# Late routers' exponentials on GpSimd, a lighter start, and 14 mask products in a decoder layer with a mixture of experts

## The chip, the core and the metric

The kernel runs on one core of one Trainium2 chip. The engines are named as in the profile: PE (TensorE), DVE (VectorE), ACT (ScalarE), POOL (GpSimd) and SP (SyncE, which here only issues DMAs). The metric is the device time of one launch in microseconds; lower is better.

## What is computed

One decoder layer over 32 sequences of 128 tokens, width 128, 16 heads of 8, with a context of 120 rows per sequence. It is fp32 at the interface:

```python
x = _layernorm(x + _attn(x, x, x, sa_..., True), ln1_g, ln1_b)
x = _layernorm(x + _attn(x, encoder_output, encoder_output, ca_..., False), ln2_g, ln2_b)
x = _layernorm(x + _moe(x, router_w, router_b, e_w1, e_b1, e_w2, e_b2), ln3_g, ln3_b)

def _moe(x, rw, rb, w1, b1, w2, b2):          # E = 8 experts, K = 2, FF = 512
    router_weights = jax.nn.softmax(xf @ rw + rb, axis=-1)
    topw, topi = jax.lax.top_k(router_weights, K)
    topw = jax.nn.softmax(topw, axis=-1)
    combine = jnp.zeros((T, E), xf.dtype).at[jnp.arange(T)[:, None], topi].add(topw)
    h = jax.nn.gelu(jnp.einsum('td,edf->etf', xf, w1) + b1[:, None, :], approximate=False)
    eo = jnp.einsum('etf,efd->etd', h, w2) + b2[:, None, :]
    out = jnp.einsum('etd,te->td', eo, combine)
```

## The kernel before

The order of everything is written out by hand, in two blocks with a barrier of all engines between them. Every engine has its own program, and semaphores join them.

**Attention** (`attention`) walks 64 units, each one sequence of self (kind 0) or cross attention (kind 1), in slots n = -11 to 66. Unit n has its four score steps u = 0..3 in slot n; the row maxima of unit n + 4 are taken in the same slot, so the first scores are computed at n = -4. A group is 4 sequences. Its source rows are turned, and keys and queries are projected in fp32 and split into three bf16 parts: the first by ACT (`keys_first`, `queries_first`), the rest by DVE (`keys_rest`, `queries_rest`), the second part by ACT, the third by POOL (`keys_third`, `queries_third`). SP stores each part to DRAM (`store_keys`, `store_queries`) and loads them back in head-major form into one of 5 ring buffers (`pack`, `k_pack`, `q_pack`). Two rows of each `k_pack` hold 1.0 (`ones`), by which the row maxima are subtracted in the product. A self unit's score step is one matmul that adds the causal mask (`mask`, 128x512) and four score products of 128 columns; DVE then takes the maxima of the bank (`row_maximum`).

**Routing.** Tokens are routed in four parts: `first_router` (tiles 0-11) and `second_router` (12-19) in attention, `third` (20-27) and `fourth` (28-31) in the mixture. Each one turns x2, computes logits on PE, subtracts the maximum (`shift_logits`, DVE), takes the exponential, chooses the best and the second expert (`choose_best`, `choose_second`, 16 small DVE instructions), counts on PE, computes where rows go (`places`, DVE), and weighs the two (`weigh`, which needs the exponential of the gap between both). `scatter` then stores each tile's rows to `rows_dram`, two indirect DMAs per tile issued by POOL.

**Mixture** (`mixture`) runs 39 blocks of 256 rows: `turn(j+2)`, `up(j+1)`, `down(j)` on PE, Gelu on ACT, `finish` on DVE, and indirect stores of results by POOL. The first 12 blocks (early) hold rows that were stored in attention. Block 12 and later (late) can be loaded only when the rows of the fourth router and the padding rows (`pad`, one 130 KB store per expert by SP, 8 of them, after `last_blocks_needed`) have landed. Exp and Gelu need different tables on ACT, and each change of table is an ACT_TABLE_LOAD. Attention needs Exp alone.

Of the kernel before, what the change touches and what calls it, by code (L numbers as in the profile page):

```python
# [12 lines left out]
GB = 4  # L13
# [12 lines left out]
EPS = 1e-5  # L26
SCORE_SCALE = 1.0 / float(HD) ** 0.5
# [86 lines left out]
class Router:  # L114
# [83 lines left out]

    def exp_gap(self):
# [55 lines left out]
    def places(self, counts):  # L255
# [17 lines left out]
        link(v.tensor_tensor(w8["pos"][:], w8["within"][:], ahead[now][:], ALU.add))  # L273
# [75 lines left out]
def attention(nc, ctx, t, x2_all, banks, tables, rows_dram, counts_early, counts_tab, early_done, shared, keep_sem, closing):  # L349
# [37 lines left out]
    recip = sb("recip", [SQ, 2, H])  # L387
    heads = sb("heads", [SQ, 2, D])
# [21 lines left out]
    first_in, early_in, late_in = sem("first_in"), sem("early_in"), sem("late_in")  # L410
# [28 lines left out]

    block = ctx.enter_context(nc.Block())  # L440
# [16 lines left out]
    first_loads, early_loads, late_loads = [], [], []  # L457
# [5 lines left out]
    for k, p in ((SELF, "sa"), (CROSS, "ca")):  # L463
        into = early_loads if k == SELF else late_loads
        for w, tile in (("wv", wv), ("wo", wo)):
            into.append((tile[k][:], t[f"L0_xattn_{p}_{w}"]))
        into.append((bv[k][:], column(f"L0_xattn_{p}_bv")))
        into.append((bo_rows[k][:], t[f"L0_xattn_{p}_bo"].partition_broadcast(128)))
        late_loads.append((ln_g_rows[k][:], t[f"L0_xattn_ln{k + 1}_g"].partition_broadcast(128)))
        late_loads.append((ln_b_rows[k][:], t[f"L0_xattn_ln{k + 1}_b"].partition_broadcast(128)))  # L470
    for w, tile in (("wk", wk), ("wq", wq)):
        late_loads.append((tile[CROSS][:], t[f"L0_xattn_ca_{w}"]))
    for w, tile in (("bq", bq), ("bk", bk)):
        late_loads.append((tile[CROSS][:], column(f"L0_xattn_ca_{w}")))
    late_loads.append((tables["rw"][:], t["L0_xattn_router_w"]))
    late_loads.append((tables["rb_rows"][:], t["L0_xattn_router_b"].partition_broadcast(128)))
    late_loads.append((ln_g_col[:], column("L0_xattn_ln1_g")))
    late_loads.append((ln_b_col[:], column("L0_xattn_ln1_b")))
    FIRST_LOADS, EARLY_LOADS, LATE_LOADS = (16 * len(x) for x in (first_loads, early_loads, late_loads))
# [3 lines left out]
    def _(sp):  # L483
# [21 lines left out]
        def pack(h):  # L505
# [4 lines left out]
            else:  # L510
                sp.wait_ge(k_ones, 2 * (h + 1))
# [27 lines left out]
        for n in SLOTS_:  # L539
# [12 lines left out]
            if n == FIRST_SLOT:  # L552
                for dst, src in late_loads:
                    sp.dma_start(dst, src).then_inc(late_in, 16)
                load_x(2)
                load_context(0)
            for i, kind, g in groups_at(TURN_AT, n + 3):
                if kind == SELF and g > 2:
                    load_x(g)
                if kind == CROSS and g > 0:  # L560
                    load_context(g)
            for h in range(UNITS // 2):
                if PACK_AT[h] == n:
                    pack(h)
            if 16 <= n < 16 + 2 * E_ and n % 2:
# [6 lines left out]
    def _(pe):  # L572
# [21 lines left out]
        def project_keys(i, kind, g):  # L594
            if i == 0:
                pe.wait_ge(first_in, FIRST_LOADS)
            if (kind, g) == (CROSS, 0):
                pe.wait_ge(late_in, LATE_LOADS)
# [1170 lines left out]
```

## Time and profile before

| | us |
|---|---|
| median of 3 runs | 672.34 (666.14 to 673.8) |
| profiled execution | 676.79 |
| its span | 675.0 |
| PE busy | 550.7 (82%) |
| ACT, DVE, POOL busy | 369.2, 377.1, 373.4 |
| mean granted TensorE clock | 0.872 of 2.4 GHz |

The profiled execution is 4.45 us above the median and 1.79 us above its span. Attention takes the time up to about 455 us, the mixture up to about 626 us, and the closing sum and layernorm the rest. All rows below give times from the start of the span.

### The profile page before, as it was taken

The numbers are of one execution on the slowest core, as the hardware profiler recorded it, in microseconds if no ns is written. First come the engines' busy times: TensorE is split into PE (matmuls) and PEld (weight loads), VectorE is DVE, ScalarE is ACT, GpSimd is POOL, SyncE is SP. The second block draws the span as 40 slices with busy tenths as digits, with TensorE's granted clock in tenths as the row PEclk, the third lists the DMA queues.
The fourth block names the chain that finished last, engine by engine and source line by source line (L and its number), as shares of the span: only waits on it lengthen the run. The fifth ranks groups of instructions, "written<-read, shape, count | busy, mean of one in ns | idle before, by whom it ended". The sixth has DMA issues, their size and how long they took to land. (4 is left out here: it accounts for less than half of the span.)

```text
span 675.0 us, 17748 instructions
## 1 busy us (share of the span) xinstructions
PE 550.7 (82%) x6028; PEld 401.5 (59%) x6067; DVE 377.1 (56%) x1106; ACT 369.2 (55%) x823; POOL 373.4 (55%) x521
## 2 busy tenths in 40 slices
PE   3698998788888987888888778747888999999490
PEld 1245554555655555556565456536788999999230
DVE  7745666566766675765775547525552434343182
ACT  2216676676776686676666557424844444444052
POOL 4206766765448356464338752663377377755274
PEclk9557999899998998999667876767889999999795
DMA  4964564766777688758544420106445555553542
GB/s 124 268 151 107 160 140 120 162 162 156 137 183 169 124 183 233 150 124 165 94 117 122 134 72 3 38 29 163 106 131 163 140 162 155 158 149 102 177 143 73
DMA packets 128165, 91.95 MB, mean 136 GB/s; under 512 B 26360, under 2 KB 117752, under 8 KB 128088
## 3 DMA queue, kind: packets, MB, share of 16 engines
q1 hardware_dynamic: 123544, 81.56, 50.7%
q0 software_dynamic: 4544, 9.38, 4.1%
q8 instruction: 46, 0.75, 0.5%
q14 instruction: 31, 0.25, 0.1%
HBM read 52.14 MB, written 38.24 MB: 134 GB/s over the span
## 5 line engine op out<-in xcount | busy, mean ns | idle before, releaser
L947 DVE TENSOR_REDUCE row_max<-bank 128x4 f32<-128x512 f32 (+1 forms) x256 | 166.8, 669 | 137.5 <-PE bank L658 132.1
L832 ACT ACTIVATE probs<-bank 128x512 f32<-128x512 f32 (+1 forms) x256 | 148.8, 594 | 64.4 <-PE bank L665 60.2
L658 PE MATMUL bank<-k_pack,q_pack 48*128 48x128 bf16 (+1 forms) x1024 | 107.2, 234 | 25.8 <-issue 8.1
L1125 POOL TENSOR_SCALAR_AFFINE_SELECT probs<-probs 128x512 f32<-128x512 f32 x128 | 80.3, 635 | 71.1 <-ACT probs L832 70.6
L658 PEld LDWEIGHTS bank<-k_pack,q_pack 48*128 48x128 bf16 x1024 | 63.8, 101 | 87.0 <-issue 72.5
L665 PE MATMUL bank<-q_pack,k_pack 50*128 50x128 bf16 (+1 forms) x1024 | 107.8, 237 | 0.4 <-ACT probs L832 0.4
L1522 ACT ACTIVATE hidden<-bank,b_all 128x256 f32<-128x256 f32 x156 | 64.8, 472 | 64.0 <-PE bank L1453 63.1
L1463 PE MATMUL bank<-w_all,hidden 128*128 x624 | 79.0, 282 | 7.9 <-ACT hidden L1522 7.1
L1463 PEld LDWEIGHTS bank<-w_all,hidden 128*128 128x128 f32 x624 | 78.1, 198 | 10.6 <-issue 8.8
L1453 PE MATMUL bank<-x_t,w 128*128 128x256 f32 x312 | 75.9, 387 | 0.0
L1698 POOL DMA_INDIRECT result_dram<-result,where x54 | 51.7, 958 | 35.1 <-DVE result L1598 23.8
L665 PEld LDWEIGHTS bank<-q_pack,k_pack 50*128 50x128 bf16 (+1 forms) x1024 | 69.7, 122 | 2.3 <-issue 0.8
L1453 PEld LDWEIGHTS bank<-x_t,w 128*128 128x128 f32 x312 | 57.8, 196 | 6.6
L1589 DVE TENSOR_TENSOR plain<-bank,b_all 128x256 f32<-128x256 f32 x39 | 16.6, 425 | 69.1 <-PE bank L1463 66.2
L687 PE MATMUL bank<-probs,v_ext_cross 120*32 120x128 f32 x1024 | 41.8, 314 | 7.5 <-DVE summed_cross L987 5.0
L649 PE MATMUL bank<-mask,ident_b 128*128 128x512 bf16 x90 | 38.8, 431 | 4.8 <-DMA q_pack<-q_dram 4.7
L687 PE MATMUL bank<-probs,v_ext_self 128*32 128x128 f32 x1024 | 36.2, 284 | 3.9 <-DVE summed_self L987 1.5
L687 PEld LDWEIGHTS bank<-probs,v_ext_cross 120*32 120x32 f32 x1024 | 31.4, 125 | 13.3 <-issue 5.6
L1140 POOL TENSOR_TENSOR k_parts<-k_res,k_parts 128x512 bf16<-128x512 f32 (+1 forms) x16 | 18.0, 1127 | 38.0 <-ACT k_parts L806 38.0
L844 ACT ACTIVATE values<-bank 128x256 f32<-128x256 f32 x64 | 24.5, 383 | 26.2 <-PE bank L687 26.2
L694 PE MATMUL bank<-ident,values 128*128 128x128 f32 x128 | 31.2, 329 | 9.1 <-ACT values L844 8.9
L1133 POOL CAST max_parts<-row_max 128x32 bf16<-128x32 f32 x32 | 6.8, 211 | 47.9 <-DVE row_max L947 47.9
(333 smaller groups left out, 991.0 us busy)
## 6 DMA issues: line engine op xcount, KB each, us to landing
q_pack<-q_dram SPq DMA_DIRECT2D x64, 192.0 KB, 4.8
w<-in_L_xattn_e_w SPq DMA_DIRECT2D x39, 256.0 KB
q_dram<-q_parts SPq DMA_DIRECT2D x16, 384.0 KB, 3.2
k_pack<-k_dram SPq DMA_DIRECT2D x32, 192.0 KB, 4.2
k_pack<-k_dram SPq DMA_DIRECT2D x32, 180.0 KB, 3.9
q_dram<-q_parts SPq DMA_DIRECT2D x16, 256.0 KB, 3.7
f_y<-result_dram SPq DMA_DIRECT2D x16, 256.0 KB, 6.1
x_rows<-rows_dram SPq DMA_DIRECT2D x27, 130.0 KB
```

The lines of the kernel that those rows point to most:

```text
L649: nc.tensor.matmul(bank[:], ident_b[:], mask[:].rearrange("p h k -> p (h k)"), start=True, stop=False)
L658: mm = nc.tensor.matmul(bank[:, i * keys_n:(i + 1) * keys_n], q_pack[r0:r0 + ROWS, r_n, a, j_n * SQ:(j_n + 1) * SQ], k_pack[r0:r0 + ROWS, ...
L665: mm = nc.tensor.matmul(t_bank[u % 2][0:keys, i * SQ:(i + 1) * SQ], k_pack[r0:r0 + ROWS + SHIFT, r, a, j * keys:(j + 1) * keys], q_pack[r0 ...
L687: mm = nc.tensor.matmul(o_bank[k % 2][32 * j:32 * j + 32, SQ * side:SQ * (side + 1)], flat[:, at:at + 32], probs[0:keys, k % 2, PROB_SLOT[ ...
L694: mm = nc.tensor.transpose(o_bank[k % 2][:, 256 + 128 * side:384 + 128 * side], values[:, k % 2, side], ident[:])
L832: nc.scalar.activation(probs[0:keys, n % 2, 4 * u:4 * u + 4].rearrange("p h q -> p (h q)"), t_bank[u % 2][0:keys, :], ACT.Exp, scale=SCORE ...
L947: v.tensor_reduce(row_max[:, h % 2, j, NAT_SIDE[u], 4 * (u // 2):4 * (u // 2) + 4], n_bank[u % 2][:, 0:4 * keys].rearrange("p (h k) -> p h ...
L1125: gp.affine_select(out=p, in_=p, compare_op=ALU.is_ge, fill=0.0, base=0, pattern=[[0, 4], [1, SQ]], channel_multiplier=-1).then_inc(select ...
L1453: nc.tensor.matmul(hb[2 * i + c // 2][:, c % 2 * BLK:(c % 2 + 1) * BLK], w1[r][:, c * 128:(c + 1) * 128], xt[i][:], start=True, stop=True) ...
L1463: mm = nc.tensor.matmul(yb[i][:, a * D:(a + 1) * D], hid[i][:, c, a * 128:(a + 1) * 128], w2[:, bass.ds(e, 1), c, :].rearrange("p a d -> p ...
L1522: nc.scalar.activation(hid[i][:, c, :], hb[2 * i + c // 2][:, c % 2 * BLK:(c % 2 + 1) * BLK], ACT.Gelu, bias=b1[:, bass.ds(e, 1), c]).then ...
L1698: gp.indirect_dma_start(result_dram, bass.IndirectOffsetOnAxis(ap=where[r][:, a:a + 1], axis=0), res[r][:, a, :], None).then_inc(placed[r] ...
```

## The change

1. **Loads.** Of the 16 loads that SP issued ahead of the first store of keys (`late_loads`), 4 stay there; 12, and one more list entry that moves with them, are `rest_loads` in slots 0 to 4. The loads of x group 2 and context group 0 move to later slots.
2. **Fills.** The ones in `k_pack` were 10 DVE memsets of 32 partitions and are 5 POOL memsets of all 128. The two zero fills of `v_ext` on POOL move from the setup to slots -4 and -3.
3. **Tables.** ACT evaluates one Exp before its first wait, and one Gelu at the head of the mixture.
4. **Mask products.** PE issues 14 matmuls of the mask with the identity at n = -4, ahead of its wait for the first packed buffer. Nobody reads them.
5. **Second router.** `places` is cut in two (`tile_starts`, `places`), and its 8 tiles are stored at other slots.
6. **Third and fourth router.** The exponentials are e raised to the value, by `tensor_tensor` with `pow` on POOL. The third's whole choice, its places and its weights come ahead of the first block on DVE; `third.counts` is in block 0 (was 1), `fourth.counts` in block 2 (was 3); the fourth's choice follows block 0 (was 1); the two fills of `pad` on DVE follow block 2 (were ahead of the third's choice). POOL has `fourth.power_gap` after the third's first 8 stores.

```diff
+    def power_logits(self, e):
+        self.await_(pool, "shift_done", 1)
+        pool.tensor_tensor(self.w8["expo"][:], self.rep(e), self.w8["shifted_logit"][:], ALU.pow).then_inc(self.sems["exped"], 1)
+    def power_gap(self, e):
+        self.await_(pool, "gap_done", 1)
+        pool.tensor_tensor(self.w1["egap"][:], e, self.w1["gap"][:], ALU.pow).then_inc(self.sems["gap_exped"], 1)
...
+    SECOND_STORES = ((60, 3), (61, 1), (61, 3), (63, 1), (63, 3), (64, 1), (64, 3), (65, 1))
...
+            if n == -LEAD:
+                for i in range(WARM):
+                    nc.tensor.matmul(n_bank[i % 2][:], ident_b[:], mask[:].rearrange("p h k -> p (h k)"), start=True, stop=True)
...
+        act.wait_ge(ident_done, 1)
+        nc.scalar.activation(exp_seen[:], ident[:, 0:1], ACT.Exp)
...
-        def ones(r):
-            for r0 in (32, 96):
-                v.memset(k_pack[r0:r0 + 32, r].rearrange("p a t -> p (a t)"), 1.0).then_inc(k_ones, 1)
+        def ones(r):
+            gp.memset(k_pack[:, r].rearrange("p a t -> p (a t)"), 1.0).then_inc(k_ones, 1)
...
-    if 60 <= n < 64 and u in (1, 3):
-        second_router.scatter([2 * (n - 60) + u // 2])
+    if (n, u) in SECOND_STORES:
+        second_router.scatter([SECOND_STORES.index((n, u))])
...
+        ones(0)
+        ones(1)
         for n in SLOTS_:
+            if n == -7:
+                for r in range(2, RING):
+                    ones(r)
+            if n in (-4, -3):
+                values_frame(n + 4)
...
+            third.power_logits(closing.euler[:])
+            third.power_gap(closing.euler[:])
+            fourth.power_logits(closing.euler[:, 0:GB])
...
-            third.scatter(range(THIRD_TILES))
+            third.scatter(range(GB))
+            fourth.power_gap(closing.euler[:, 0:GB])
+            third.scatter(range(GB, THIRD_TILES))
             fourth.scatter(range(GB))
```

How SP's queue stands up to the first packed buffer, before (16 loads at L554, here from the last four on, then two more, then the stores of keys and queries):

```order
24 L554 DMA rw<-in_L_xattn_router_w 128x8
25 L554 DMA rb_rows<-in_L_xattn_router_b 128x8
26 L554 DMA ln_g_col<-in_L_xattn_ln_g 128x1
27 L554 DMA ln_b_col<-in_L_xattn_ln_b 128x1
28 L488 DMA x_all<-in_x 128x4x128
29 L493 DMA ctx_in<-in_ctx 120x4x128
30 L498 DMA k_dram<-k_parts 128x3x512
```

and after:

```order
12 L575 DMA ln_b_rows<-in_L_xattn_ln_b 128x128
13 L575 DMA wo_cross<-in_L_xattn_ca_wo 128x128
14 L575 DMA bv_cross<-in_L_xattn_ca_bv 128x1
15 L575 DMA bo_rows_cross<-in_L_xattn_ca_bo 128x128
16 L519 DMA k_dram<-k_parts 128x3x512
```

The store of keys is the 31st row of the queue before and the 17th after.

ACT at the head of the mixture, before (`third_expo` and `fourth_expo` are the exponentials, `third_rows` the staged rows, `hidden` the Gelu of block 0):

```order
485 L192 ACTIVATE third_x_t<-bank 128x512 x2
486 L1243 ACTIVATE x_all<-closing_sum,closing_offset,closing_rstd 128x128 x4
487 L1513 ACTIVATE x_t<-bank 128x256 x2
488 L197 ACTIVATE third_expo<-third_shifted_logit 128x64
489 L207 ACTIVATE third_rows<-x_all 128x4x128 x2
490 L192 ACTIVATE fourth_x_t<-bank 128x512
491 L197 ACTIVATE fourth_expo<-fourth_shifted_logit 128x32
492 L1356 TENSOR_LOAD block_expert
493 L1356 ISA x2
494 L1522 ISA
495 L1522 ACT_TABLE_LOAD
496 L1522 ACTIVATE hidden<-bank,b_all 128x256
```

and after:

```order
486 L1573 ACT_TABLE_LOAD
487 L1573 ACTIVATE gelu_seen<-minus_half 128x1
488 L193 ACTIVATE third_x_t<-bank 128x512 x2
489 L1278 ACTIVATE x_all<-closing_sum,closing_offset,closing_rstd 128x128 x4
490 L1549 ACTIVATE x_t<-bank 128x256 x2
491 L193 ACTIVATE fourth_x_t<-bank 128x512
492 L218 ACTIVATE third_rows<-x_all 128x4x128 x2
493 L1392 TENSOR_LOAD block_expert
```

The table load stands first, and no exponential stands ahead of block 0's Gelu.

POOL in the same place, before (`rows_dram<-third_rows` are the third router's stores):

```order
280 L1250 TENSOR_TENSOR x_all<-x_all,closing_gain 128x512
281 L1252 TENSOR_TENSOR x_all<-x_all,closing_add 128x512
282 L304 DMA rows_dram<-third_rows,third_slot 36608x130 x16
283 L304 DMA rows_dram<-fourth_rows,fourth_slot 36608x130 x8
```

and after:

```order
284 L1285 TENSOR_TENSOR x_all<-x_all,closing_gain 128x512
285 L1287 TENSOR_TENSOR x_all<-x_all,closing_add 128x512
286 L203 TENSOR_TENSOR third_expo<-euler,third_shifted_logit 128x64
287 L208 TENSOR_TENSOR third_egap<-euler,third_gap 128x8
288 L203 TENSOR_TENSOR fourth_expo<-euler,fourth_shifted_logit 128x32
289 L320 DMA rows_dram<-third_rows,third_slot 36608x130 x8
290 L208 TENSOR_TENSOR fourth_egap<-euler,fourth_gap 128x4
291 L320 DMA rows_dram<-third_rows,third_slot 36608x130 x8
292 L320 DMA rows_dram<-fourth_rows,fourth_slot 36608x130 x8
```

Three powers stand ahead of the third's stores, and one among them.

## Rows read from the trace of the kernel before

**Rows 1.** The page's slices of the span: PE's granted clock in tenths, 40 slices of 16.9 us.

```profile
PEclk9557999899998998999667876767889999999795
```

**Rows 2.** Timeline, 0 to 40 us: start, duration, engine, line, operation [idle before, releaser].

```profile
5.08 1.28 ACT L795 ACT_TABLE_LOAD   x1 [4.95 <-PE bank L590]
...
9.19 0.69 ACT L801 ACTIVATE k_parts<-bank,bk_self 128x512 bf16<-128x512 f32 x1 [2.23 <-PE bank L602]
...
12.49 1.76 DVE L936 MEMSET k_pack<- 32x2048 bf16 x1 [0.48 <-issue]
...
14.29 0.75 DVE L1006 SCALAR_TENSOR_TENSOR k_res<-bank,bk_self,k_parts 128x512 f32<-128x512 f32 x1
14.37 2.93 SPq L498 DMA_DIRECT2D k_dram<-k_parts  x3
...
26.82 0.59 PE L649 MATMUL bank<-mask,ident_b 128*128 128x512 bf16 x1 [4.71 <-DMA q_pack<-q_dram]
...
38.63 0.69 DVE L947 TENSOR_REDUCE row_max<-bank 128x4 f32<-128x512 f32 x1 [0.39 <-PE bank L658]
```

**Rows 3.** The same timeline: a fill on POOL of 2048 elements a partition.

```profile
2.81 1.79 POOL L1099 MEMSET v_ext_self<- 128x2048 f32 x1
```

**Rows 4.** Timeline, 40 to 75 us: the first step of slot 0.

```profile
50.65 0.63 PE L649 MATMUL bank<-mask,ident_b 128*128 128x512 bf16 x1
```

**Rows 5.** Busy time by engine in 1 us stretches; the column before the last two is PE's granted clock.

```profile
58.00:59.00 1.00, 1.00 (x17) 0.42 (x11) 0.60 (x1) 0.92 (x2) 0.33 (x1) 0.78 0.00 0
```

**Rows 6.** Timeline, the end of attention.

```profile
426.58 1.10 POOL L304 DMA_INDIRECT rows_dram<-early_rows,second_slot  x1 [3.70 <-DVE early_rows L287]
...
443.63 0.88 ACT L855 ACTIVATE x_all<-summed_cross,offset,rstd 128x128 f32<-128x128 f32 x2 [4.00 <-POOL offset L1155]
...
454.14 0.18 DVE L1000 BATCH_NORM_AGGREGATE closing_mean_var<-stats 128x2 f32<-128x6 f32 x1
```

**Rows 7.** Timeline, the head of the mixture.

```profile
455.99 1.04 POOL L1236 TENSOR_TENSOR closing_rstd<-closing_var_eps,minus_half 128x4 f32<-128x4 f32 x1
...
457.11 0.20 POOL L1238 TENSOR_TENSOR closing_offset<-closing_neg_mean,closing_rstd 128x4 f32<-128x4 f32 x1
...
460.89 1.26 POOL L1252 TENSOR_TENSOR x_all<-x_all,closing_add 128x512 f32<-128x512 f32 x1
...
461.27 0.97 DVE L228 TENSOR_TENSOR third_shifted_logit<-third_logit,third_top 128x64 f32<-128x64 f32 x1
...
462.99 3.26 DVE L1637 MEMSET pad<- 128x3840 f32 x1 [0.75 <-issue]
...
469.12 0.23 ACT L197 ACTIVATE fourth_expo<-fourth_shifted_logit 128x32 f32<-128x32 f32 x1 [2.88 <-DVE fourth_shifted_logit L228]
469.25 0.22 DVE L247 TENSOR_REDUCE third_best_b<-third_prob_b 128x8 f32<-128x64 f32 x1
...
470.54 0.22 DVE L252 TENSOR_TENSOR third_chosen<-third_one_a,third_one_b 128x64 bf16<-128x64 f32 x1
470.60 1.28 ACT L1522 ACT_TABLE_LOAD   x1 [1.26 <-issue]
...
473.60 3.78 PE L1463 MATMUL bank<-w_all,hidden 128*128 x16 [5.27 <-ACT hidden L1522]
```

**Rows 8.** PE's granted clock around that gap, 1 us each, as rows 5.

```profile
471.00:472.00 1.00, 0.00 (x0) 0.00 (x0) 0.00 (x0) 0.99 (x2) 0.00 (x0) 0.73 1.25 136
```

**Rows 9.** Timeline, from the third router's stores to block 12.

```profile
482.70 1.09 POOL L304 DMA_INDIRECT rows_dram<-third_rows,third_slot  x1 [20.55 <-DVE third_rows L287]
...
495.69 0.16 DVE L1606 CAST pad_row<-pad_at 1x8 int32<-1x8 f32 x1
...
511.92 0.96 POOL L304 DMA_INDIRECT rows_dram<-fourth_rows,fourth_slot  x1 [0.30 <-issue]
...
512.88 0.40 SPq L1394 DMA_DIRECT2D rows_dram<-pad  x1
...
519.50 0.44 PE L1443 MATMUL bank<-ident,x_rows 128*128 128x128 f32 x2 [2.15 <-DMA x_rows<-rows_dram]
```

More of the change, by code:

```diff
@@ L26 @@
 EPS = 1e-5
+EULER = 2.718281828459045
 SCORE_SCALE = 1.0 / float(HD) ** 0.5
@@ L272, in places @@
         v.tensor_tensor(counts[:], ahead[now][:, n - 1], totals[:, n - 1], ALU.add).then_inc(self.sems["counts_read"], 1)
-        link(v.tensor_tensor(w8["pos"][:], w8["within"][:], ahead[now][:], ALU.add))
+        self.starts = ahead[now]
+    def places(self):
+        v, w8, link = self.nc.vector, self.w8, self.link
+        link(v.tensor_tensor(w8["pos"][:], w8["within"][:], self.starts[:], ALU.add))
         link(v.tensor_tensor(w8["within"][:], w8["pos"][:], self.rows(self.tables["region"][:]), ALU.add))
@@ L1482, in body @@
                     third.await_(pe, "counts_read", 1)
+                if is_block(n, r, 2):
+                    wait(pe, plain_done, 2)
+                    fourth.counts()
                 if is_block(n, r, 3):
@@ L1533, in first_body @@
                 if j == 1:
-                    third.exp_gap()
                     fourth.copy_rows(0, 0)
                     fourth.copy_rows(0, 1)
-                if j == 3:
-                    fourth.exp_gap()
+            nc.scalar.activation(gelu_seen[:], closing.minus_half[:, 0:1], ACT.Gelu)
             for g in range(THIRD_GROUPS):
@@ L1622, in body @@
                 if is_block(n, r, 0):
-                    third.places(counts_third)
-                    third.weigh()
-                if is_block(n, r, 1):
                     fourth.choose_best()
                     fourth.choose_second()
+                if is_block(n, r, 1):
+                    fourth.tile_starts(count_all)
+                    fourth.places()
+                    fourth.weigh()
                 if is_block(n, r, 2):
-                    fourth.places(count_all)
-                    fourth.weigh()
+                    v.memset(pad[:, :, :, 0:D], 0.0).then_inc(consts, 1)
+                    v.memset(pad[:, :, :, SHARE:ROW], 0.0).then_inc(consts, 1)
                 if is_block(n, r, 3):
@@ L1636, in _ @@
             third.shift_logits()
-            v.memset(pad[:, :, :, 0:D], 0.0).then_inc(consts, 1)
-            v.memset(pad[:, :, :, SHARE:ROW], 0.0).then_inc(consts, 1)
             third.choose_best()
+            third.choose_second()
             fourth.shift_logits()
-            third.choose_second()
+            third.tile_starts(counts_third)
+            third.places()
+            third.weigh()
             first_turns(dve, body)
```

95 lines of the change are left out of this document (49 added, 46 removed).

## The prediction

> **What bounds the kernel now.** I read the slices of the page first [rows 1]: PE's granted clock is in tenths, and its second to fourth slice, some 50 us, stand at 5, 5 and 7. PE is the engine most used, so half clock there is time. The first slice stands at 9, but a clock is only noted when it changes: the durations of its fp32 products are those of the slow stretch, so PE runs at 1.2 GHz from the start. It goes up to 2.4 GHz at 58.8 us [rows 5], where the mean of the microsecond is 0.78.
>
> Then the timeline of the start, asking of each step what came last [rows 2]. ACT has the first part of the keys at 9.88 (9.19 + 0.69). SP stores it only at 14.37, because 16 loads and two more stand ahead. DVE takes the rest of the keys only at 14.29, because its fills run until 14.25 (12.49 + 1.76). So the store path is late by about 4.4 us on two engines at once. The first score product runs at 26.82, after PE has waited 4.71 us for a packed buffer. From there each score step takes 1.08 us (DVE's 0.69 and its 0.39 of waiting for PE), and slot 0 begins at 50.65 [rows 4].
>
> At the end of attention [rows 6] POOL starts the second router's stores at 426.58; ACT waits 4.00 us at 443.63 for a layernorm whose POOL part stands behind 12 of them. DVE is the last engine to end, at 454.32, and the next block begins at about 455.3.
>
> In the mixture [rows 7] ACT cannot begin block 0's Gelu before the fourth router's exponential at 469.12, and then loads a table; PE begins `down` of block 0 at 473.60 after 5.27 us of nothing, at half clock again [rows 8]. The third router's stores start at 482.70, and PE reaches block 12 at 519.50, having waited 2.15 us for its rows [rows 9]. What ends last ahead of these rows is SP's chain: `pad_row` at 495.69 (+0.16), last padding store at 512.88, rows turned 6.62 us later. From block 12 on PE is full, so what moves block 12 moves the end.
>
> **The start.** The table load of 1.28 us is done while ACT has nothing else, so the first key part is ready at 8.6. SP now has 4 loads in place of 18 there, each about 0.5 us of issue, and is free by then. DVE has no fills and follows at once. So the whole chain of splits, stores and packs moves by 14.29 - 8.6 = 5.7 us: buffer at 21.1. Cover: the fills go to POOL, at 1.79 us per 2048 elements of a partition [rows 3]; two of them stand where two fills of `v_ext` stood, so POOL's setup is no longer, and three more (5.4 us) stand between the groups 0 and 1, whose buffer is needed only at slot 0. Without that cover they would cost up to 5.4 us. The loads moved to slots 0 to 4 (about 0.4 us of SP each) stand ahead of packs that are two slots early.
>
> The 14 mask products: PE was free at 22.11 (26.82 - 4.71), now at about 16.5. 512 columns at 1.2 GHz are 0.43 us, 14 of them 6.0 us: 22.5, or about 21.5 if the clock comes up in them. First score at 22.0, **4.8 us earlier**. They cost 1 us over the buffer.
>
> What they bring is the clock. In rows 2 a step's five products (1024 columns) are PE's 1.08 us at 1.2 GHz; at 2.4 GHz PE needs half and DVE's 0.69 is the bound, about 0.74 with its gap. The 23.8 us from 26.82 to 50.65 are 16 steps (17.3) and 6.5 of turns and projections; at full clock 16 x 0.74 + 3.3 = 15.1, so 8.7 less. Together 13.5. Splits and DMAs of groups 1 and 2 keep their own length and can take some back; I take **-12** for the start, with -5 (no clock at all) and -15 (some also in slots 0 to 2) as ends.
>
> **The end of attention.** DVE's second half of the places moves behind one residual add, which lets PE go 2 us earlier, and the layernorm is no longer behind 12 stores but 6: 4.00 more. But POOL has the same 16 stores of 1.26 us (0.96 + 0.30, as in rows 9), the same layernorm and the same gain to do after 426.58, and now ends with stores, whose landing the barrier waits for. POOL ended before DVE by less than 3 us, and a landing takes about that. The gain is hidden behind POOL: **0**, between -2 and +1.
>
> **The mixture.** The unknown is the price of a power over many elements. The nearest row is the same operation over 4 elements, 1.04 us, where a multiplication takes 0.20 [rows 7]. Lower bound: all the excess is fixed, so 64 elements cost about 1.2 us. Upper bound: all is by the element, 0.26 us each, so 64, 32, 8 and 4 elements cost 16.6, 8.3, 2.1 and 1.04. With 0.20 fixed and 0.21 each it is 13.6 for 64. I take up to 2.5 us for 64: POOL's other operations show little by the element (0.20 us for 4, 1.26 us for 512, two inputs each). This is the weakest step.
>
> With it: the third's shifted logits stand at 462.24 (461.27 + 0.97). ACT's new table load at the head costs 0.4 us there. Power to 465.1, then 15 small DVE instructions of 0.22 us and a gap, 3.9 us: chosen at 469.0, about when the fourth's shift ends anyway (469.1). So the power is just hidden; each us above 2.5 is on the path. Then places and weights, 3.5 us, and POOL's first store at **473.8, 8.9 us earlier** than 482.70. The fills of `pad` (3.26 us) stood inside this path and leave it. ACT loses its wait of 2.88, the exponential and the table load, 4.4 in all, takes the copy of the staged rows (1.1) and the 0.4: `down` of block 0 at 470.7, 2.9 earlier; PE's gap is then short, and the clock need not fall as it did in rows 8.
>
> What is late next: the fourth's gap power stands behind 8 stores. 473.8 + 8 x 1.26 + 1.04 = 485.0; DVE waits there to weigh, and behind it are queued the `finish` of blocks 2 and 3, some 1.9 us each with the read of the block's expert. So `pad_row` comes at 489.4, 6.3 earlier. SP's 17.2 us to the last padding store are its own issue time and stay: 506.6, block 12 at 513.2, **-6.3**. POOL's last fourth store would be at 504.3 and PE ready at about 510: both covered.
>
> A row on two engines bears on this: DVE's subtraction at 461.27 took 0.97 us while POOL added at 460.89 for 1.26, and both ended within 0.1 us; the like DVE rows take 0.22 us. So a DVE instruction with two inputs can wait for a POOL operation to end. The Trainium skill (GPSIMD Engine Reference, Key points) says that GpSimd shares its SBUF interfaces with VectorE and contends with DVE instructions of two SBUF inputs; by that rule, the trace agrees, the places would stand still while a long power runs. It adds nothing at 2.5 us and about 2 us at 16.6.
>
> **Sum.** -12 + 0 - 6.3 = -18.3. On the profiled execution, 676.79: 658.5. That execution lies 4.45 above the median, so I set it against the median: 672.34 - 18.3 = **654**.
>
> **Rivals.**
>
> A. *The clock comes up and falls back.* With DVE as the bound PE is busy about 0.43 of every 0.74 us. For it: PE was never raised between 27 and 58 us though its rows show it nearly full, so these products count for little. Against: from slice 5 to 18 [rows 1] the clock stays at 9 or 8 with cross-attention slots that are hardly denser. Price: the 8.7 us; start -5, total -11.3: **661**. The Trainium skill (TensorE: Matmul & The Clock Gate, A second HAM failure mode) says just this of bf16 products that cycle through PSUM banks with short idle stretches: the clock swings. By its rule this is the case; no row here shows it.
>
> B. *Powers by the element (the slower side).* Place: POOL ahead of the third's stores. At 0.26 us each: 462.6 + 16.6 + 3.9 + 2.1 + 8.3 = 493.5, then places (held by POOL), first store at about 496, `pad_row` at 511.6, 15.9 later. With -12 from the start, +4: **676**. At 0.21 each it is +11, so 671. It decides from about 0.22 us per element on. For: the 0.84 us above a multiplication has no like among POOL's rows as a fixed cost. Against: the flatness of those rows.
>
> C. *The change does not do what it says:* the first buffer comes no earlier, since its DMAs are slowed by the loads left, or are on POOL's fills. Then only the mixture's 6.3: **666**.
>
> **Chances.** Forecast 0.45, A 0.20, B 0.28, C 0.07. A change of 1%, 6.7 us, is about what a measurement of this kernel can tell. Faster by more: the forecast, nearly all of A, a part of C: 0.65. Within 1%: the cheap half of B, most of C: 0.24. Slower: B together with A's start: 0.11. The range takes in -15 at the start with -9 in the mixture (648) and B at its full price (676).
>
> **What would show it.** The first L671 score product at 21 to 23 us, not 26.8; DVE's row maxima 0.7 to 0.8 us apart after it, and PE's clock at 1.0 from about 22 us on (A: back at 0.5). Slot 0 at 37 to 39. The power of 128x64 on POOL below 2.5 us (B: above 10). The third's first store 18 or 19 us after the block begins, not 27.4. One ACT_TABLE_LOAD in the mixture. Block 12 turned 58 us after the block begins, not 64. The prediction is wrong if the power is dear, if the clock falls, or if attention's later slots wait for something other than PE and give the start back.

## The result, and the profile after

The changed kernel takes 689.74 us (median of 4 runs, 685.96 to 694.5) against 672.35 (4 runs, 666.14 to 673.8) for the kernel before on the same chip: a ratio of 1.0267, 95% interval 1.0211 to 1.0324. That is 17.4 us slower where 18 us faster were forecast, and outside the range. The profiled execution took 694.5 us, its span is 692.7 (675.0 before). Some executions of most kernels here run a few us longer than the rest; the medians below are over all executions, the ratios and their intervals leave the longer ones out, so the two can differ a little.

First the granted clock in 40 slices of the span, of the kernel after.

```profile
PEclk9679998999998989997788768567679999999795
```

The second to fourth slice, 5, 5 and 7 in [rows 1], are 6, 7 and 9 now; slice 26, at the end of attention, is a 5 that was not there: PE stands still in it. Then the timeline of the start (start, duration, engine, line, operation, idle time before and what ended it), to be laid beside [rows 2, 4].

```profile
7.88 0.69 ACT L824 ACTIVATE k_parts<-bank,bk_self 128x512 bf16<-128x512 f32 x1 [2.23 <-PE bank L624]
8.60 3.10 SPq L519 DMA_DIRECT2D k_dram<-k_parts  x3
8.69 0.75 DVE L1027 SCALAR_TENSOR_TENSOR k_res<-bank,bk_self,k_parts 128x512 f32<-128x512 f32 x1 [8.57 <-ACT k_parts L824]
...
15.96 3.19 PE L779 MATMUL bank<-mask,ident_b 128*128 128x512 bf16 x14
...
20.98 0.39 PE L671 MATMUL bank<-mask,ident_b 128*128 128x512 bf16 x1 [1.83 <-DMA q_pack<-q_dram]
...
25.89 0.61 PE L671 MATMUL bank<-mask,ident_b 128*128 128x512 bf16 x1
...
26.98 0.61 PE L671 MATMUL bank<-mask,ident_b 128*128 128x512 bf16 x1
...
43.71 0.38 PE L671 MATMUL bank<-mask,ident_b 128*128 128x512 bf16 x1
...
44.13 0.21 POOL L1157 CAST max_parts<-row_max 128x32 bf16<-128x32 f32 x1 [2.58 <-DVE row_max L968]
```

The store path is 5.6 to 5.8 us earlier, as worked out, and the first score product runs at 20.98. The 14 mask products take 3.19 us, 0.23 each: they run at full clock. But at 25.89 and 26.98 a mask product takes 0.61 us again and the steps lie 1.09 apart. Stretches of 1 us (busy time by engine; the third number from the end is PE's granted clock) show when the clock came and went:

```profile
15.00:16.00 1.00, 1.00 (x3) 0.18 (x2) 0.44 (x1) 0.52 (x1) 1.00 (x2) 0.69 0.81 170
16.00:17.00 1.00, 1.00 (x6) 0.46 (x5) 0.98 (x3) 0.66 (x2) 1.00 (x2) 1.00 1.00 243
...
21.00:22.00 1.00, 1.00 (x7) 0.44 (x8) 0.27 (x1) 0.00 (x0) 0.79 (x2) 1.00 1.24 176
22.00:23.00 1.00, 0.86 (x6) 0.27 (x5) 1.00 (x3) 0.00 (x0) 0.00 (x0) 0.72 1.25 212
23.00:24.00 1.00, 0.89 (x6) 0.44 (x5) 1.00 (x3) 0.63 (x1) 0.17 (x1) 0.50 1.24 219
...
42.00:43.00 1.00, 1.00 (x5) 0.21 (x4) 0.00 (x0) 0.53 (x1) 0.00 (x0) 0.54 1.25 195
43.00:44.00 1.00, 1.00 (x9) 0.60 (x7) 0.73 (x2) 0.16 (x1) 0.00 (x0) 1.00 1.12 267
```

The granted clock goes from 0.5 to 1.0 at about 15.6 us (a mean of 0.69 in the stretch from 15 to 16): it rises during the last projection, some 0.3 us before the first mask product. PE then runs at 2.4 GHz up to about 22.4 us, through the first two score steps, and at 1.2 GHz from then to about 43. Slot 0 begins at 43.71, against 50.65.

Next the end of attention and the head of the mixture, beside [rows 6, 7].

```profile
421.58 1.10 POOL L320 DMA_INDIRECT rows_dram<-early_rows,second_slot  x1 [4.22 <-DVE early_rows L303]
...
440.17 0.80 PE L725 MATMUL bank<-wo_cross,heads_t 128*128 128x128 f32 x2 [0.37 <-ACT heads_t L872]
...
441.66 0.18 DVE L1021 BATCH_NORM_AGGREGATE closing_mean_var<-stats 128x2 f32<-128x6 f32 x1
...
445.66 0.96 POOL L320 DMA_INDIRECT rows_dram<-early_rows,second_slot  x1 [0.30 <-issue]
...
451.97 1.94 PE L168 MATMUL bank<-ident,x_all 128*128 128x128 f32 x8 [11.01 <-PEq L1786]
451.98 0.24 POOL L1267 TENSOR_SCALAR closing_var_eps<-closing_mean_var 128x4 f32<-128x4 f32 x1 [5.36 <-POOLq L1786]
```

PE and DVE end attention 12.5 us earlier than before (441.66 against 454.14), yet the mixture begins at 451.97 instead of 455.36. PE stands still for 11.01 us. The one engine at work there is POOL, with its stores.

In the mixture, on POOL, DVE, SP and PE, beside [rows 7, 9]:

```profile
457.51 1.27 POOL L1287 TENSOR_TENSOR x_all<-x_all,closing_add 128x512 f32<-128x512 f32 x1
...
458.10 0.76 DVE L239 TENSOR_TENSOR third_shifted_logit<-third_logit,third_top 128x64 f32<-128x64 f32 x1
...
458.93 10.54 POOL L203 TENSOR_TENSOR third_expo<-euler,third_shifted_logit 128x64 f32<-128x64 f32 x1 [0.16 <-DVE third_shifted_logit L239]
...
463.24 0.34 SPq L1408 DMA_DIRECT2D w<-in_L_xattn_e_w  x1
...
473.37 0.24 PE L184 MATMUL bank<-third_chosen,ones_b 128*128 128x64 bf16 x1 [7.56 <-DVE third_chosen L263]
...
473.47 1.64 POOL L208 TENSOR_TENSOR third_egap<-euler,third_gap 128x8 f32<-128x8 f32 x1 [3.99 <-DVE third_gap L264]
475.07 5.44 POOL L203 TENSOR_TENSOR fourth_expo<-euler,fourth_shifted_logit 128x32 f32<-128x32 f32 x1
475.34 0.22 DVE L289 TENSOR_TENSOR third_pos<-third_within,third_ahead 128x64 f32<-128x64 f32 x1
...
480.68 1.09 POOL L320 DMA_INDIRECT rows_dram<-third_rows,third_slot  x1 [0.18 <-ACT fourth_rows L218]
...
490.66 1.04 POOL L208 TENSOR_TENSOR fourth_egap<-euler,fourth_gap 128x4 f32<-128x4 f32 x1
491.74 0.17 DVE L301 TENSOR_SCALAR fourth_den<-fourth_egap 128x4 f32<-128x4 f32 x1 [4.07 <-POOL fourth_egap L208]
...
494.60 3.26 DVE L1662 MEMSET pad<- 128x3840 f32 x1 [0.75 <-issue]
...
497.95 0.39 SPq L1436 DMA_DIRECT2D rows_dram<-pad  x1
499.33 0.38 SPq L1417 DMA_DIRECT2D first_x<-rows_dram  x1
...
507.09 0.69 PE L1479 MATMUL bank<-ident,first_x 128*128 128x128 f32 x2 [19.27 <-DMA first_x<-rows_dram]
...
536.66 0.44 PE L1479 MATMUL bank<-ident,x_rows 128*128 128x128 f32 x2 [1.54 <-DMA x_rows<-rows_dram]
```

Read SP's rows first. After the weights of block 4 at 463.24 it issues nothing for 34.7 us. Its next instruction stores the padding rows behind the last block, and waits for `consts`, that is for the fills of `pad`. DVE does these fills at 494.60, behind the fourth router's weights, which waited 4.07 us for a power that stood behind 8 stores. Behind that store in SP's queue are the rows and weights of block 5 and all later ones. So PE has nothing for 19.27 us, and block 12 is turned 84.7 us after the block begins (64.1 before). The powers take 10.54, 5.44, 1.64 and 1.04 us for 64, 32, 8 and 4 elements a partition.

In the kernel before the same store follows SP's row ahead of it at once:

```profile
466.62 0.34 SPq L1372 DMA_DIRECT2D w<-in_L_xattn_e_w  x1
467.01 0.43 SPq L1400 DMA_DIRECT2D rows_dram<-pad  x1
```

The fills had ended 0.7 us earlier there (466.30), so SP did not wait.

### The profile page after: what moved, and what is told of

Same layout as the page of the kernel before. It is cut to its first block and busy times, and to the rows that moved or that the text cites. A ratio compares the mean times of both kernels' runs of the same rounds, so it can differ in the third digit from the quotient of the medians.

```text
span 692.7 us, 17769 instructions
## 1 busy us (share of the span) xinstructions
PE 551.2 (80%) x6042; PEld 402.9 (58%) x6081; DVE 359.7 (52%) x1096; ACT 363.5 (52%) x817; POOL 401.5 (58%) x531
## 5 line engine op out<-in xcount | busy, mean ns | idle before, releaser
L680 PE MATMUL bank<-k_pack,q_pack 48*128 48x128 bf16 (+1 forms) x1024 | 105.4, 231 | 29.1 <-ACT probs L855 11.9
L687 PE MATMUL bank<-q_pack,k_pack 50*128 50x128 bf16 (+1 forms) x1024 | 106.4, 235 | 0.4 <-ACT probs L855 0.4
L1489 PE MATMUL bank<-x_t,w 128*128 128x256 f32 x312 | 77.6, 394 | 0.0
L1489 PEld LDWEIGHTS bank<-x_t,w 128*128 128x128 f32 x312 | 58.8, 199 | 7.1 <-issue 0.2
L1621 DVE TENSOR_TENSOR plain<-bank,b_all 128x256 f32<-128x256 f32 x39 | 16.6, 425 | 73.7 <-PE bank L1499 72.6
L709 PE MATMUL bank<-probs,v_ext_self 128*32 128x128 f32 x1024 | 37.9, 293 | 3.8 <-DVE summed_self L1008 1.5
L671 PE MATMUL bank<-mask,ident_b 128*128 128x512 bf16 x90 | 37.4, 415 | 2.5 <-DMA q_pack<-q_dram 1.8
L716 PE MATMUL bank<-ident,values 128*128 128x128 f32 x128 | 30.9, 328 | 5.2 <-ACT values L867 4.9
L709 PEld LDWEIGHTS bank<-probs,v_ext_self 128*32 128x32 f32 x1024 | 28.8, 117 | 9.0 <-issue 5.7
L1157 POOL CAST max_parts<-row_max 128x32 bf16<-128x32 f32 x32 | 6.7, 211 | 46.8 <-DVE row_max L968 46.8
```

The source lines that it names most:

```text
L671: nc.tensor.matmul(bank[:], ident_b[:], mask[:].rearrange("p h k -> p (h k)"), start=True, stop=False)
L680: mm = nc.tensor.matmul(bank[:, i * keys_n:(i + 1) * keys_n], q_pack[r0:r0 + ROWS, r_n, a, j_n * SQ:(j_n + 1) * SQ], k_pack[r0:r0 + ROWS, ...
L687: mm = nc.tensor.matmul(t_bank[u % 2][0:keys, i * SQ:(i + 1) * SQ], k_pack[r0:r0 + ROWS + SHIFT, r, a, j * keys:(j + 1) * keys], q_pack[r0 ...
L709: mm = nc.tensor.matmul(o_bank[k % 2][32 * j:32 * j + 32, SQ * side:SQ * (side + 1)], flat[:, at:at + 32], probs[0:keys, k % 2, PROB_SLOT[ ...
L716: mm = nc.tensor.transpose(o_bank[k % 2][:, 256 + 128 * side:384 + 128 * side], values[:, k % 2, side], ident[:])
L1489: nc.tensor.matmul(hb[2 * i + c // 2][:, c % 2 * BLK:(c % 2 + 1) * BLK], w1[r][:, c * 128:(c + 1) * 128], xt[i][:], start=True, stop=True) ...
```

## The experiments

Below, "block 12" is the time from the first product of the mixture to the turn of block 12; it does not depend on how long attention took in that execution. It is 64.1 before and 84.7 after. Each kernel's ratio is to the kernel before on the same chip.

**The fills alone.** On top of the changed kernel (here and below, `...` stands for lines left out of an edit):

```diff
             third.shift_logits()
+            v.memset(pad[:, :, :, 0:D], 0.0).then_inc(consts, 1)
+            v.memset(pad[:, :, :, SHARE:ROW], 0.0).then_inc(consts, 1)
             third.choose_best()
...
-                if is_block(n, r, 2):
-                    v.memset(pad[:, :, :, 0:D], 0.0).then_inc(consts, 1)
-                    v.memset(pad[:, :, :, SHARE:ROW], 0.0).then_inc(consts, 1)
```

> The changed kernel, with only the two fills of `pad` moved: DVE does them right after the third router's shifted logits, while GpSimd computes the power. Theory F (the fills behind the fourth router's weights hold SP's queue at block 4, and PE starves 19.3 us): SP's store of the null rows comes at about 464 us instead of 497.95, PE's idle of 19.27 us is gone, block 12 is turned about 68 us after the block begins instead of 84.7, and the time is 671 to 677. Rival P (the powers by the element cost it): the third's and fourth's choices are as late as before, and the time stays at 685 or more.

677.33 us, ratio 1.0073 (1.0026 to 1.012): 11 us of the loss are gone by the medians, 13 by the ratios. SP's store and block 12 in its trace:

```profile
462.84 0.43 SPq L1436 DMA_DIRECT2D rows_dram<-pad  x1
...
518.47 0.69 PE L1479 MATMUL bank<-ident,x_rows 128*128 128x128 f32 x2 [3.96 <-DMA x_rows<-rows_dram]
```

The mixture began at 451.18, so block 12 is at 67.3, 17.4 us less. Theory F holds, though the time is just above its 671 to 677; the powers alone do not explain the loss. The time fell by less than block 12 did: behind block 12 this execution takes 159.5 us to the end of its span, that of the changed kernel 156.0. Its granted clock is part of that: 0.91 in the mean from 520 to 540 us, where the changed kernel has 1.00 from 540 on.

**The powers alone.** Additions in their place:

```diff
-        pool.tensor_tensor(self.w8["expo"][:], self.rep(e), self.w8["shifted_logit"][:], ALU.pow)
+        pool.tensor_tensor(self.w8["expo"][:], self.rep(e), self.w8["shifted_logit"][:], ALU.add)
...
-EULER = 2.718281828459045
+EULER = 1000.0
```

> The changed kernel, with only the three powers of the late routers replaced by additions to 1000 on the same engine at the same places (this leaves the exponential out; the order of the logits, and so the choices, stay). Theory F: the fourth's weights and with them the fills come about 13 us earlier (at 485 instead of 498), so PE still starves 5 to 8 us, and the time is 675 to 680. Rival P: nothing else is wrong, and the time is what was forecast for the mixture, 6.3 us below before, with 3.4 from the start: 661 to 664. The addition of 128x64 takes 0.2 to 0.4 us.

682.57 us, 1.0135 (1.0086 to 1.0185); the ratio stands for 680 us, the upper end of theory F's range, and both are far from the 661 to 664 of rival P. The additions take 0.30, 0.24, 0.20 and 0.22 us, and PE still starves:

```profile
450.13 0.30 POOL L203 TENSOR_TENSOR third_expo<-euler,third_shifted_logit 128x64 f32<-128x64 f32 x1 [0.16 <-DVE third_shifted_logit L239]
...
486.30 0.69 PE L1479 MATMUL bank<-ident,first_x 128*128 128x128 f32 x2 [17.12 <-DMA first_x<-rows_dram]
```

The idle time was sized too low (17.12 us where 5 to 8 were expected), because PE's early blocks are done earlier too. Block 12 is at 72.2 (515.37 - 443.18).

**Both.** The two edits above together.

> Both of the others: fills right after the third's shifted logits, and additions in place of powers. If the forecast was right in all but these two (powers dear, fills in front of SP's loads), block 12 is turned about 58 us after the block begins and the time is 660 to 665. If something else in the mixture's new order also costs, it stays above 668.

664.52 us, 0.9871 (0.9794 to 0.9948); block 12 at 56.5. The four together, block 12 in us:

```
                      power   addition
fills late            84.7    72.2
fills early           67.3    56.5
```

The fills cost 17.4 or 15.7 us, the powers 12.5 or 10.8: together they are the whole loss and more, and each is seen with the other in place and without it. What remains of the new order is a gain of 7.6 against 64.1, where 6.3 were forecast.

**The start alone.** The kernel before with the start's part of the change (loads, fills, early table load, 14 products; `REST_SLOTS, WARM = 5, 14`), stores and mixture as before.

> The kernel before with only the change of the start (loads, fills, early table load, 14 mask products); second router's stores and the whole mixture as before. If the start's gain of 6.5 us at slot 0 lasts through attention, whose end GpSimd does not hold in this order, the time is 665 to 667. Rival: later slots or the barrier take it back as in the changed kernel (3.4 left), 668 to 670.

669.22 us, 0.9971 (0.993 to 1.0011). The median lies in the rival's range: of some 6 us at slot 0, about 2 are left. The interval reaches from 5 us gained to 1 us lost, so the median alone doesn't decide. Its profiled execution, with a span of 662.9, was the fastest of its 10, and so no measure of the gain.

**Without the mask products.** On top of that:

```diff
-    REST_SLOTS, WARM = 5, 14
+    REST_SLOTS, WARM = 5, 0
```

> The start alone, without its 14 mask products. Theory C (the clock comes up in the products and falls back at once, so they bring nothing lasting): the first score product still runs at 20 to 21 us, the steps still take 1.08 us, slot 0 begins at 42 to 44 us as with them, and the time is within the uncertainty of the start alone, 667 to 671. Rival: the products are what the start gained by, since PE's early stretch at full clock comes from them; then the first products and slot 0 come 2 us or more later and the time is that of before, 671 or more.

669.71 us, 0.9982 (0.9937 to 1.0026).

```profile
21.13 0.58 PE L671 MATMUL bank<-mask,ident_b 128*128 128x512 bf16 x1 [5.83 <-DMA q_pack<-q_dram]
...
44.87 0.38 PE L671 MATMUL bank<-mask,ident_b 128*128 128x512 bf16 x1
```

The first score product and slot 0 come at the same times as in the start alone (20.98 and 44.28) to within 0.6 us, where the rival wanted 2. That is theory C, though slot 0 is a little later than its 42 to 44. The two intervals can't tell a gain of 1 or 2 us from none.

**A real mixture without the long power.** On top of the changed kernel:

```diff
-            nc.scalar.activation(gelu_seen[:], closing.minus_half[:, 0:1], ACT.Gelu)
             for g in range(THIRD_GROUPS):
                 third.copy_turned(g)
...
             copy_first(1)
+            third.exp_logits()
+            nc.scalar.activation(gelu_seen[:], closing.minus_half[:, 0:1], ACT.Gelu)
             fourth.copy_turned(0)
...
-                if is_block(n, r, 2):
-                    v.memset(pad[:, :, :, 0:D], 0.0).then_inc(consts, 1)
-                    v.memset(pad[:, :, :, SHARE:ROW], 0.0).then_inc(consts, 1)
...
             closing.gain(nc, pool)
-            third.power_logits(closing.euler[:])
+            gp.memset(pad[:, :, :, 0:D], 0.0).then_inc(consts, 1)
+            gp.memset(pad[:, :, :, SHARE:ROW], 0.0).then_inc(consts, 1)
             third.power_gap(closing.euler[:])
```

> The changed kernel with the third router's exponential back on ACT ahead of the table for Gelu, in a hole of 4 us there, and the fills of `pad` on GpSimd, which is idle then; the fourth's power and both gap powers stay on GpSimd. If the two causes (power of 128x64 on the path, fills in front of SP's loads) are all that was wrong, this real kernel does what the additions did: block 12 turned 56 to 58 us after the block begins, time 662 to 667. Rival: the fourth's power of 5.4 us, or fills on GpSimd, now stand in front of the third's stores and hold them: block 12 at 60 or more, time above 668.

```profile
459.38 3.30 POOL L1720 MEMSET pad<- 128x3840 f32 x1
459.56 0.26 ACT L198 ACTIVATE third_expo<-third_shifted_logit 128x64 f32<-128x64 f32 x1
459.83 1.28 ACT L1579 ACT_TABLE_LOAD   x1
```

668.61 us, 0.9933 (0.9888 to 0.9979); block 12 at 57.9 (510.54 - 452.65). Block 12 is as expected. The time is just above its range, and above the 668 that the rival named; the rival's block 12, at 60 or more, did not come. The next two experiments show that the rest lies at the end of attention.

**The end of attention, twice.** On top of that kernel, first the stores ahead of the last gain:

```diff
-    SECOND_STORES = ((60, 3), (61, 1), (61, 3), (63, 1), (63, 3), (64, 1), (64, 3), (65, 1))
+    SECOND_STORES = {(60, 3): (0,), (61, 1): (1,), (61, 3): (2,), (63, 1): (3, 4, 5), (63, 3): (6, 7)}
```

> As the one with one exponential on ACT, with the second router's 16 stores ahead of GpSimd's last gain instead of 6 of them behind it. Theory E (the block of the mixture begins when the last store has landed, some 5.3 us after GpSimd ended it): the stores end 2.7 us earlier against their first, the mixture begins 27 to 28 us after the first store instead of 30.4 to 32.1, and the time is 2 to 3 us below the kernel with one exponential on ACT. Rival (GpSimd's last work of any kind sets it): nothing moves, 30 us or more.

667.12 us, 0.9903 (0.9864 to 0.9941): 1.5 us less by the medians, where 2 to 3 were expected, and the intervals overlap.

Then, instead, the stores' old places:

```diff
+    SECOND_STORES = ((60, 1), (60, 3), (61, 1), (61, 3), (62, 1), (62, 3), (63, 1), (63, 3))
...
                 r2.tile_starts(counts_early)
-            if (n, u) == (60, 2):
                 r2.places()
```

> As the one with one exponential on ACT, with the places and stores of the second router where the kernel before has them. Theory E: the layernorm stands behind 12 stores again and DVE ends last; the mixture begins 28.8 us after the first store and 2.7 us after PE's last attention product, not 11; the time is 1 to 3 us below the kernel with one exponential on ACT. Rival: the earlier layernorm is worth what the stores' landing costs, and the two are equal.

664.32 us, 0.9859 (0.9774 to 0.9944). The intervals overlap; the traces say more. POOL's row at the mixture's beginning, of the first and of the second kernel:

```profile
454.07 0.24 POOL L1267 TENSOR_SCALAR closing_var_eps<-closing_mean_var 128x4 f32<-128x4 f32 x1 [3.65 <-POOLq L1785]
```

```profile
446.52 0.24 POOL L1266 TENSOR_SCALAR closing_var_eps<-closing_mean_var 128x4 f32<-128x4 f32 x1 [3.65 <-POOLq L1784]
```

Both stand 3.65 us behind POOL's last addition, though DVE's last row ends 8.5 us before the mixture in the first and 1.7 in the second. The row of the kernel before has the same 3.65:

```profile
455.36 0.24 POOL L1233 TENSOR_SCALAR closing_var_eps<-closing_mean_var 128x4 f32<-128x4 f32 x1 [3.65 <-POOLq L1747]
```

It is 3.65 in all eleven kernels of this study in which POOL ends attention with that addition, and 5.1 to 5.4 in the six in which it ends with a store. So POOL sets the beginning of the mixture, in the kernel before too. From the second router's first store on it needs 28.8 us (28.8 with the stores ahead of the gain as well, not the 27 to 28 of theory E, by which the landing of the last store decides), in the changed order 30.2 to 32.1.

**One part at a time on the kernel before.** First the whole mixture of the changed kernel behind the old attention:

> The kernel before with only the changed mixture (powers, order, fills), attention as before. If the whole loss is in the mixture, whose block 12 came 20.5 us later against its beginning, the time is 690 to 694, that is 1.027 to 1.033 of before, and block 12 is turned 84 to 85 us after the block begins. Rival: the start's half clock or the stores' new places are part of the loss; then it stays below 686.

690.71 us, 1.0298 (1.0239 to 1.0357), block 12 at 84.4: the mixture alone loses as much as the whole change.

The same with the edit "a real mixture" from above:

> The kernel before with only the mended mixture (the third's exponential on ACT, fills of `pad` on GpSimd, the rest of the new order). Block 12 at 57 to 59 us after the block begins in place of 64.1, time 665 to 668. Against the same mixture behind the new start (664.3 with the old stores' places) it says what the start is worth in the end: 2 us or less if attention gives it back, 6 or more if not.

666.48 us, 0.9914 (0.9873 to 0.9955), as expected. With the new start the same mixture took 664.32: 2.2 us for the start by the medians, which come from two different sets of runs.

And the stores alone:

```diff
-            if 60 <= n < 64 and u in (1, 3):
-                second_router.scatter([2 * (n - 60) + u // 2])
+            if (n, u) in SECOND_STORES:
+                second_router.scatter([SECOND_STORES.index((n, u))])
...
+            if (n, u) == (60, 2):
                 r2.places()
```

> The kernel before with only the places and stores of the second router as changed. Theory E: PE's last product of attention comes 9 to 11 us before the mixture instead of 1.9, but the mixture begins 30 to 31 us after the first store instead of 28.8, so nothing is gained and about 2 us are lost: 672 to 675. Rival: the earlier layernorm helps: 668 or less.

674.34 us, 1.0045 (1.0008 to 1.0081): a loss of 2.5 us by the medians and 3.0 by the ratio, the size that theory E named.

```profile
443.24 0.49 PE L720 MATMUL bank<-wo_cross,heads_t 128*128 128x128 f32 x2 [0.37 <-ACT heads_t L866]
...
448.13 0.95 POOL L320 DMA_INDIRECT rows_dram<-early_rows,second_slot  x1 [0.30 <-issue]
...
454.23 1.94 PE L168 MATMUL bank<-ident,x_all 128*128 128x128 f32 x8 [10.50 <-PEq L1769]
```

PE is done 10.5 us early for nothing: 32.0 us lie between the first store (422.21) and the mixture, some more than expected.

**A version that beats both.** On the kernel with the stores' old places, `pad_row` ahead of the wait for the power:

```diff
-                link(v.tensor_tensor(pad_at[:], count, region[0:1], ALU.add))
-                v.tensor_copy(pad_row[:], pad_at[:]).then_inc(last_count, 1)
...
+            def pad_rows():
+                dve.wait_ge(consts, CONSTS)
+                fourth.await_(dve, "counts_read", 1)
+                link(v.tensor_tensor(pad_at[:], count_all[0:1, :], region[0:1], ALU.add))
+                v.tensor_copy(pad_row[:], pad_at[:]).then_inc(last_count, 1)
...
                 if is_block(n, r, 1):
                     fourth.tile_starts(count_all)
+                    pad_rows()
                     fourth.places()
+                if is_block(n, r, 2):
                     fourth.weigh()
```

> The best so far (new start, old stores' places, mended mixture) with `pad_row` computed right after the counts of the fourth router, ahead of the wait of 4.07 us for the gap's power, and the weights one block later. If SP's chain of padding stores is what block 12 waits for, the first of them is issued 31 us after the block begins instead of 35.9 and block 12 is turned 55 to 57 us after it instead of 58.9; the time is 661 to 663. Rival: GpSimd's last store of the fourth router, 50.7 us after the block begins, is the later one; then block 12 stays within 1 us.

660.92 us, 0.9851 (0.9799 to 0.9903).

```profile
478.34 1.56 SPq L1429 DMA_DIRECT2D rows_dram<-pad  x2
...
503.80 0.69 PE L1478 MATMUL bank<-ident,x_rows 128*128 128x128 f32 x2 [2.59 <-DMA x_rows<-rows_dram]
```

The mixture began at 447.44: first padding store at 30.9 (35.9 in the kernel with the stores' old places), block 12 at 56.4, both as expected.

**What the start is worth.** Left open was whether its gain at slot 0 lasts. The version above with the attention of the kernel before (its start and all), once more as it is, and with `WARM = 0`:

> The best kernel (its mixture, the old places of the stores) behind the start of the kernel before. If the 6.2 us that the new start gains at slot 0 last to the end, this takes 666 to 668 against 661 for the same with the new start; if attention gives most of it back, 662 to 664.

> The best kernel with the new start, once more beside its two variants on one chip: 659 to 662. Its difference to the one behind the old start is the value of the new start: 6 us if the gain at slot 0 lasts, 2 us if attention gives it back.

> The best kernel without the 14 mask products. Theory C (they bring nothing that lasts): within 1 us of the best kernel. Rival (they put the clock's later rises earlier): 2 us or more above it.

664.36 us behind the old start (0.9889, 0.9844 to 0.9933), 660.98 behind the new (0.9887, 0.9831 to 0.9943), 660.14 without the products (0.986, 0.981 to 0.991): again theory C, within 1 us. By the medians the start is worth 3.4 us; by the ratios, which overlap fully, nothing could be told. That and the pairs above give 1.9, 2.2 and 3.4. The traces say more: the mean time of POOL's split of the row maxima (L1157 of the changed kernel, 32 of them in a trace), over 4 traces with the old start (that of the mended mixture behind the old attention is left out) and the 12 with the new:

```
split          2nd     5th     9th    17th    25th    last
old start     50.4    83.7   133.7   223.2   318.8   416.4
new start     44.3    76.6   128.2   216.9   313.2   411.5
spread (sd)    0.6     1.1     1.8     1.7     2.2     3.5
```

The spread is the larger of the two groups'. The gain is 6.1 us at slot 0 (44.13 in the changed kernel) and 4.9 at the last one (there 414.26), with an uncertainty of some 2 us by then. So a part of it lasts. Whether that is 2 or 5 us isn't settled; that it is far from 12 is. How it divides between loads, fills and the early table load was not tried; the products have a small part at slot 0, where the 2nd split comes at 44.2 in the mean of the ten traces with them and at 44.9 in the two without.

## Why the prediction was wrong, point by point

**The start, -12.** The path of splits, stores and packs was read rightly (20.98, forecast 21 to 23), and no row up to there shows a wait for a fill. The term that failed is the 8.7 us of clock. Rival A was the case: the clock was up for the first two steps and fell at 22.4. Slot 0 came at 43.71, not at 37 to 39. The products did not raise it in this execution, as it stood at full 0.3 us before the first of them; in the trace of the start alone it rose at 16.9, among them. In nine of the ten traces with the products the first score product begins at full clock, in neither of the two without; it had fallen by 25.7 in all of them, and came back only at 42 us or later. The Trainium skill (TensorE: Matmul & The Clock Gate, A second HAM failure mode) describes swings of the clock for bf16 products that cycle through PSUM banks. The trace agrees in the fall during such products (granted clock 1.00, then 0.50 from 22.4 on); that the short idle stretches are the cause was not tested. My argument from slices 5 to 18 does not carry over to these steps. The clock before was also misread by a little: a mean of 0.78 from 58 to 59 puts its rise at 58.4, not at 58.8. Size in the end: 2 to 5 us, at or below the end of -5 that stood in the text.

**The end of attention, 0.** It was taken between -2 and +1 and is +2.5 by the median. The wrong reading came first: DVE was called the last engine because its last row ended 1.04 us before the mixture. POOL's row at the beginning of the mixture, with 3.65 us behind its last addition, was the one that decides. With a store as POOL's last instruction in place of the addition, 3.65 us become 5.1 to 5.4, and that alone is a loss of 1.5 us.

**The power, up to 2.5 us.** It takes 10.54. Four sizes give 0.158 us an element and 0.4 fixed. The bounds (1.2 and 16.6) held it; the choice was wrong. It rested on other operations of POOL that cost little by the element, and those are another kind: an addition of 64 takes 0.30 us in the second experiment. The nearest row was the power of 4 elements, and it was read as a fixed price. Rival B had the mechanism and the place. Its path up to the third's first store fits the measured price: 28.7 us after the block begins, where its sum with 10.5, 1.6 and 5.4 gives 28.6, without the 2.5 us that it added for places held by POOL. Its bound, by which it decides only from 0.22 us an element on, was wrong: at 0.158 the powers cost 10.8 us of block 12 with the fills early, so the mixture would have lost 3.2 us. One path was in no term: the change lets PE count the third's choice in block 0, and PE waits 7.56 us for it at 473.37.

**The fills, "leave it".** This is the step that cost most, and it was in no term and no rival. The prediction followed the fills on DVE, where they were a gain of 3.26 us, and not to those who wait for `consts`. In the kernel before SP passes that wait at 467.01, so no row shows any waiting. Moved to 494.60 the fills hold SP for 34.7 us and PE for 19.27: 17.4 us of block 12. Yet without them the changed kernel still takes 677.33 us (ratio 1.0073): the power and the clock alone had already undone the forecast gain.

**The rest of the mixture, -6.3.** With cheap exponentials and early fills it is -7.6. There the third's first store comes 19.5 us after the block begins (forecast 18 or 19) and `down` of block 0 at 16.7 (forecast 15.3), so the new order did about what was worked out. One step of its sum does not close: from chosen at 469.1 and 3.5 us of places and weights to a first store at 473.8 there are 1.2 us that no term names. The fourth's gap power behind 8 stores held DVE as described (4.07 us), and the last kernel shows that this wait was worth moving `pad_row` past it.

**The contention.** The prediction let a long power stop DVE's instructions with two inputs. At 475.34 DVE adds 128x64 in 0.22 us while a power runs on POOL for 5.44. The Trainium skill (GPSIMD Engine Reference, Key points) has GpSimd contend with just these; beside POOL's addition at 457.51 the trace agrees, as DVE's subtraction at 458.10 takes 0.76 us and ends within 0.1 us of it; for a power the trace does not agree. That reading added nothing to the sum.

**The sum.** Within the mixture the parts add up: -7.6 for the new order, +10.8 for the powers and +17.4 for the fills are the 20.6 us by which block 12 is late. One part at a time, by medians: mixture +18.9, stores +2.5, start -1.9, together +19.5 against +17.4 for all at once. The difference is within what the medians can tell.

## What to carry to other kernels

When a step is moved later, look up every wait on its semaphore in all queues, the DMA queue's above all: it holds everything behind the wait, and a profile of the old order shows no row for a wait that was always met. When the only row of an operation is a small one and costs several times its cheap like, let the excess grow with the size until a second size says otherwise. At a barrier compare, for each engine, its last row plus what that engine needs to get out, not the last rows alone.

## What the runs showed of the hardware

- A power with two tensors on GpSimd: 1.04, 1.64, 5.44 and 10.54 us for 4, 8, 32 and 64 fp32 elements a partition, that is 0.158 us each and 0.4 fixed; additions of the same shapes take 0.20 to 0.30. On ACT the exponential of 128x64 took 0.26 us, and the table load for the next function 1.28.
- From GpSimd's last addition to its first instruction behind the barrier there are 3.65 us in eleven kernels, and from its last indirect store 5.1 to 5.4 in six.
- GpSimd fills 3840 fp32 elements a partition in 3.30 us, DVE in 3.26.
- While a power runs on GpSimd, DVE's additions of two inputs keep their 0.22 us (475.34); beside a GpSimd addition of 128x512 a DVE subtraction of 128x64 took 0.76 us (458.10).
- The end of attention moves by 3.5 us (standard deviation) from one execution to the next among kernels with the same start.
